# Probabilities of four attention steps turned by VectorE blocks and 16 SBUF transfers instead of TensorE; h turned through DRAM and normalised by ScalarE

### What does this kernel compute?

```python
h = relu(layernorm(x))                       # over the last axis
q, k, v = h @ Wq + bq, h @ Wk + bk, h @ Wv + bv   # 8 heads of 64
scores = q @ k.T / 8 + (1 - adj) * -1e9
attn = softmax(scores)                       # 256 x 256 for each head
x = x + (attn @ v) @ Wo + bo
h = relu(layernorm(x))
x = x + (adj @ h) @ W1 + b1
```

### Which lines change?

The probabilities of steps 12, 16, 20 and 24 (the first step of batches 3 to 6) are no longer turned by TensorE. VectorE transposes their 32x32 blocks (`blocks_of`, two instructions of 128x512, placed before `omain_of`), SyncE issues 16 transfers from SBUF to SBUF, each of 32 rows of 1 KB (`turn_probabilities`), and ScalarE and VectorE make the high and low parts from the tile that has been put together, in SBUF (`pT_hi_of_turned` stands in ScalarE's program before the exponentials of the next step). The layout of `prob` changes so that each block row is contiguous. For h of batches 4 to 7, ScalarE normalises with the relu in place of VectorE, and the 16 transfers become 4 to DRAM and, once they have landed, one back. Storing a batch and loading the next one move one step later, from c = 0 to c = 1. `attended_late` returns False throughout and has no effect.

```diff
--- before.py
+++ after.py
...
-        h_blocks = sb("h_blocks", [P, DC, NT, P])
-        h_turned = h[:, :, :].rearrange("p t d -> p (t d)").rearrange("p (k n) -> p k n", n=N)
+        QUADS = P // QUAD
+        h_blocks = sb("h_blocks", [P, QUADS, DC, NT, QUAD])
+        h_turned = h[:, :, :].rearrange("p t d -> p (t d)").rearrange("p (a k t j) -> p a k t j", a=QUADS, k=DC, t=NT)
+        h_aside = nc.dram_tensor("h_aside", (QUADS, QUAD, QUADS, DC * NT * QUAD), F32).ap()
...
-        prob = sb("prob", [P, 2, NT, N])
+        prob = sb("prob", [P, 2, NT, NT, P])
...
+        def in_blocks(tile):
+            return tile.rearrange("p k (s e c j) -> p (k s) e c j", s=2, e=2, j=QUAD)
+
+        prob_blocks, prob_turned = in_blocks(stage[:, 0, 2:4, :]), in_blocks(stage[:, 1, 2:4, :])
...
+        TURNED_BY_DMA = tuple(range(12, LAST - 4, 4))
...
+        def by_dma(g):
+
+            return g in TURNED_BY_DMA
...
+        def attended_late(g):
+
+            return False
...
+        def in_quarters(tile):
+
+            return tile.rearrange("p m (t a j) -> p (m t) a j", t=NT, j=QUAD)
+
+        def h_chunks(part):
+
+            return h_turned[:, :, chunks_of(part), :, :].rearrange("p a k t j -> p (k t) a j")
...
-                    for q in range(QUADS):
-                        source = h_blocks[a * QUAD:(a + 1) * QUAD, :, :, q * QUAD:(q + 1) * QUAD].rearrange("p k t j -> p (k t) j")
-                        to = h_turned[q * QUAD:(q + 1) * QUAD, :, :].rearrange("p k (t m) -> p (k t) m", t=NT)[:, :, a * QUAD:(a + 1) * QUAD]
-                        sp.dma_start(to, source).then_inc(h_turned_ready, 16)
+                    sp.dma_start(h_aside[:, :, a, :].rearrange("q r x -> r q x"),
+                                 h_blocks[a * QUAD:(a + 1) * QUAD, :, :, :, :].rearrange("p q k t j -> p q (k t j)")).then_inc(h_aside_ready, 16)
+                sp.wait_ge(h_aside_ready, (n - FIRST_BY_BLOCKS + 1) * QUADS * 16)
+                sp.dma_start(h_turned.rearrange("p a k t j -> p (a k t j)"), h_aside.rearrange("q r a x -> (q r) (a x)")).then_inc(h_turned_ready, 16)
...
+            def turn_probabilities(g):
+
+                k = TURNED_BY_DMA.index(g)
+                if k > 0:
+                    sp.wait_ge(pT_hi_done, (TURNED_BY_DMA[k - 1] + 1) * 2)
+                    sp.wait_ge(pT_ready, (TURNED_BY_DMA[k - 1] + 1) * 2)
+                else:
+                    for piece in (2, 3):
+                        sp.wait_ge(w_lo["w1"][piece], 1)
+                sp.wait_ge(prob_blocks_ready, k * 2 + 2)
+                for q in range(QUADS):
+                    for a in range(QUADS):
+                        sp.dma_start(prob_turned[q * QUAD:(q + 1) * QUAD, a, :, :, :].rearrange("p e c j -> p (e c j)"),
+                                     prob_blocks[a * QUAD:(a + 1) * QUAD, q, :, :, :].rearrange("p e c j -> p (e c j)")).then_inc(prob_turned_ready, 16)
...
+                if c == 1 and i >= 3:
+                    store_out(i - 3)
+                if by_dma(g):
+                    turn_probabilities(g)
                 if c == 3 and FIRST_BY_BLOCKS <= i + 2 < NB:
                     turn_blocks(i + 2)
-                if c == 0 and i >= 3:
-                    store_out(i - 3)
-                if c == 0 and i >= 3 and i - 3 + RING < NB:
+                if c == 1 and i >= 3 and i - 3 + RING < NB:
...
-                    pool.tensor_tensor(prob[:, e, :, :], prob[:, e, :, :],
-                                       rtotal[:, e * NT:(e + 1) * NT].unsqueeze(2).to_broadcast((P, NT, N)),
+                    pool.tensor_tensor(prob[:, e, :, :, :], prob[:, e, :, :, :],
+                                       rtotal[:, e * NT:(e + 1) * NT].unsqueeze(1).unsqueeze(3).to_broadcast((P, NT, NT, P)),
                                        ALU.mult).then_inc(prob_ready, 1)
...
-                    act.activation(hT[0][:, chunks_of(part), :], h_turned[:, chunks_of(part), :], ACT.Relu).then_inc(hi_done[kind], 1)
+                    act.activation(in_quarters(hT[0][:, chunks_of(part), :]), h_chunks(part), ACT.Copy).then_inc(hi_done[kind], 1)
...
+            def pT_hi_of_turned(g, e):
+                act.wait_ge(prob_turned_ready, turned_count(g))
+                act.wait_ge(attn_filled, g * 2)
+                act.activation(in_quarters(pT[0][:, e, :, :]), prob_turned[:, :, e, :, :].rearrange("p a c j -> p c a j"), ACT.Copy).then_inc(pT_hi_done, 1)
...
-                if g >= 1:
+                if g >= 1 and not by_dma(g - 1):
                     pT_hi(g - 1)
+                if by_dma(g - 1):
+                    for e in range(2):
+                        pT_hi_of_turned(g - 1, e)
...
-                        act.activation(prob[:, e, t, :], logit[:, e, t, :], ACT.Exp, bias=low[:, k:k + 1],
+                        act.activation(prob[:, e, :, t, :], logit[:, e, t, :].rearrange("p (m n) -> p m n", m=NT), ACT.Exp, bias=low[:, k:k + 1],
                                        scale=-1.0, accum_out=total[:, k:k + 1]).then_inc(exp_done, 1)
...
+                if c == 3 and FIRST_BY_BLOCKS <= i + 2 < NB:
+                    n = i + 2
+                    act.wait_ge(nm1_ready, (n - FIRST_BY_BLOCKS + 2) * NT)
+                    act.wait_ge(drained["ht"], n * 2)
+                    for t in range(NT):
+                        act.activation(h[:, t, :], xr[:, n % RING, t, :], ACT.Relu, bias=nm1[:, t:t + 1],
+                                       scale=rs1[:, t:t + 1]).then_inc(h_ready, 1)
...
+            def pT_lo_of_turned(g, e):
+                dve.wait_ge(pT_hi_done, g * 2 + e + 1)
+                dve.tensor_tensor(in_quarters(pT[1][:, e, :, :]), prob_turned[:, :, e, :, :].rearrange("p a c j -> p c a j"),
+                                  in_quarters(f32(pT[0][:, e, :, :])), ALU.subtract).then_inc(pT_ready, 1)
+
+            def blocks_of(g, e):
+                before = TURNED_BY_DMA.index(g) - 1
+                if before >= 0:
+                    dve.wait_ge(prob_turned_ready, turned_count(TURNED_BY_DMA[before]))
+                else:
+                    for k in (2, 3):
+                        dve.wait_ge(w_lo["wo"][k], 1)
+                dve.wait_ge(prob_ready, g * 2 + e + 1)
+                dve.transpose(prob_blocks[:, :, e, :, :].rearrange("p q c j -> p c q j"),
+                              prob[:, e, :, :, :].rearrange("p m t (q r) -> p (m t) q r", q=QUADS)).then_inc(prob_blocks_ready, 1)
...
                 logits(g, 0)
-                if g >= 1:
+                if g >= 1 and not by_dma(g - 1) and not by_dma(g):
                     pT_lo(g - 1, 0)
                     pT_lo(g - 1, 1)
                 logits(g, 1)
+                if by_dma(g - 1):
+                    pT_lo_of_turned(g - 1, 0)
+                elif by_dma(g):
+                    pT_lo(g - 1, 0)
...
                 row_sums(g, 0)
+                if by_dma(g - 1):
+                    pT_lo_of_turned(g - 1, 1)
+                elif by_dma(g):
+                    pT_lo(g - 1, 1)
...
+                if by_dma(g):
+                    for e in range(2):
+                        blocks_of(g, e)
...
-                    normalise(h, xr[:, n % RING, :, :], mv1, rs1, rs1_ready, h_ready, n)
                     if n > FIRST_BY_BLOCKS:
 
-                        dve.wait_ge(h_turned_ready, (n - FIRST_BY_BLOCKS) * QUADS * QUADS * 16)
+                        dve.wait_ge(h_turned_ready, (n - FIRST_BY_BLOCKS) * 16)
                     for t in range(NT):
                         dve.wait_ge(h_ready, n * NT + t + 1)
-                        dve.transpose(h_blocks[:, :, t, :], h[:, t, :].rearrange("p (k m) -> p k m", k=DC)).then_inc(h_blocks_ready, 1)
+                        dve.transpose(h_blocks[:, :, :, t, :].rearrange("p q k j -> p k q j"),
+                                      h[:, t, :].rearrange("p (k q j) -> p k q j", k=DC, q=QUADS)).then_inc(h_blocks_ready, 1)
...
+                    if by_dma(g):
+                        pe.wait_ge(omain_ready, g * 2)
                     pe.wait_ge(pT_ready, (g + 1) * 2)
...
             for g in range(1, LAST - 1):
                 i, c = divmod(g, PAIRS)
-                turn(g - 1)
+                if not by_dma(g - 1):
+                    turn(g - 1)
                 scores(g)
```

More of the change, by code:

```diff
@@ L203, in adjacency_layers @@
         h2_hi_done, h2_ready = sem("h2_hi_done"), sem("h2_ready")
-        h_blocks_ready, h_turned_ready = sem("h_blocks_ready"), sem("h_turned_ready")
+        h_blocks_ready, h_aside_ready, h_turned_ready = (sem(n) for n in ("h_blocks_ready", "h_aside_ready", "h_turned_ready"))
+        prob_blocks_ready = sem("prob_blocks_ready")
+        prob_turned_ready, prob_aside_ready = sem("prob_turned_ready"), sem("prob_aside_ready")
+        TURNED_BY_DMA = tuple(range(12, LAST - 4, 4))
         FIRST_BY_BLOCKS = 4
-        QUADS = P // QUAD
         def f32(ap):
@@ L215, in half_of, with turned_count, turned_by_pe @@
             return slice(e * HD, (e + 1) * HD)
+        def by_dma(g):
```

(32 more changed lines are left out.)

### Where does the old version spend its time?

How to read it: one execution, slowest core, us unless ns; L and a number is a source line. 1 busy time by engine, 2 the same in 40 slices (tenths; PEclk the granted TensorE clock), 3 DMA queues, 4 the chain that set the end, 5 groups by cost and what they waited for, 6 DMA issues and landing times.

```text
span 338.6 us, 10980 instructions; the slowest of 8 cores (337.6 to 338.6 us)
## 1 busy us (share of the span) xinstructions
PE 331.7 (98%) x4511; PEld 313.0 (92%) x4511; DVE 247.3 (73%) x700; ACT 222.2 (66%) x583; POOL 180.4 (53%) x213
## 2 busy tenths in 40 slices
PE   8899999999999999999999999999999999999996
PEld 7889999999999999999999999999999999999885
DVE  3787878688779864988469886698658763768663
ACT  2788877677877476674766658674766756775340
POOL 2174856665387726373294724765254642874341
PEclk9999999999999999999999999999999999999999
DMA  6978600000002023200240012400230001000103
GB/s 154 270 187 215 176 2 2 2 3 4 2 2 33 2 41 86 66 3 10 39 128 16 2 22 41 131 2 3 38 91 2 3 22 44 1 2 2 64 0 126
DMA packets 28362, 17.23 MB, mean 51 GB/s; under 512 B 18060, under 2 KB 22680, under 8 KB 28312
## 3 DMA queue, kind: packets, MB, share of 16 engines
q1 hardware_dynamic: 28152, 16.00, 18.4%
q0 software_dynamic: 160, 0.52, 0.9%
HBM read 10.23 MB, written 4.19 MB: 43 GB/s over the span
## 4 chain that ended last, share of the span: by engine, by line
PE 86%; DVE 4%; SPq 3%; DMA 2%; ACT 2%; issue 1%; POOL 1%; POOLq 0%; ACTq 0%; DVEq 0%
PE dense L912 37%; PE dense L856 24%; PE probT L1017 9%; PE score L998 7%; PE probT L980 4%; DMA xr<-L_gnn_Wv 2%; PE dense L1136 2%; SPq L259 1%; PE score L1136 1%; PE dense L1153 1%; DVE hT_lo L599 1%; SPq L269 1%; DVE pT_lo L599 1%; ACT prob L553 1%; PE score L835 0%
## 5 line engine op out<-in xcount | busy, mean ns | idle before, releaser
L402 POOL TENSOR_TENSOR prob<-prob,rtotal 128x512 f32<-128x512 f32 x64 | 65.8, 1042 | 71.1 <-DVE rtotal L672 71.0
L553 ACT ACTIVATE prob<-logit,low 128x256 f32<-128x256 f32 x128 | 64.3, 504 | 31.1 <-DVE low L725 30.4
L856 PE MATMUL dense<-hT_hi,wq_hi 64*128 64x256 f32 x208 | 58.3, 280 | 0.1
L856 PE MATMUL dense<-hT_hi,wk_hi 64*128 64x256 f32 x208 | 58.2, 280 | 0.0
L856 PE MATMUL dense<-hT_hi,wk_lo 64*128 64x256 f32 x208 | 57.8, 278 | 0.0
L856 PE MATMUL dense<-hT_hi,wq_lo 64*128 64x256 f32 x208 | 57.7, 278 | 0.0
L856 PE MATMUL dense<-hT_lo,wk_hi 64*128 64x256 f32 x208 | 57.6, 277 | 0.0
L856 PE MATMUL dense<-hT_lo,wq_hi 64*128 64x256 f32 x208 | 57.6, 277 | 0.0
L690 DVE SCALAR_TENSOR_TENSOR omain<-probT,bias_cols,orest 64x256 f32<-64x256 f32 x64 | 30.6, 478 | 32.1 <-ACT orest L495 30.9
L725 DVE CUSTOM_DVE_ANT_0 logit<-score,mask 128x256 f32<-128x256 f32 x128 | 48.4, 415 | 6.4 <-PE score L998 6.4
L361 POOL TENSOR_TENSOR oT_lo<-omain,oT_hi 128x256 fp32r<-128x256 f32 x32 | 23.7, 741 | 49.9 <-ACT oT_hi L499 49.9
(11 more groups left out here) (199 smaller groups left out, 1108.6 us busy)
## 6 DMA issues: line engine op xcount, KB each, us to landing
xr<-x SPq DMA_DIRECT2D x7, 512.0 KB, 4.3
out<-xr SPq DMA_DIRECT2D x7, 512.0 KB, 3.0
h<-h_blocks SPq DMA_DIRECT2D x64, 32.0 KB, 2.0
stage<-L_gnn_Wq SPq DMA_DIRECT2D x4, 256.0 KB, 6.3
stage<-L_gnn_Wk SPq DMA_DIRECT2D x4, 256.0 KB, 6.6
xr<-L_gnn_Wv SPq DMA_DIRECT2D x2, 512.0 KB, 7.8
stage<-L_gnn_Wo SPq DMA_DIRECT2D x4, 256.0 KB, 5.0
stage<-L_gnn_weight SPq DMA_DIRECT2D x4, 256.0 KB, 7.0
```

The source lines that it names most:

```text
L402: pool.tensor_tensor(prob[:, e, :, :], prob[:, e, :, :], rtotal[:, e * NT:(e + 1) * NT].unsqueeze(2).to_broadcast((P, NT, N)), ALU.mult).t ...
L553: act.activation(prob[:, e, t, :], logit[:, e, t, :], ACT.Exp, bias=low[:, k:k + 1], scale=-1.0, accum_out=total[:, k:k + 1]).then_inc(exp ...
L856: mm = pe.matmul(accs[part][:, 0:N], (wq, wk)[part][s][own, k, cols(c)], hT_of(n // PAIRS)[m][own, k, :], start=(phase == 0 and k == 0 and ...
```

### How fast was the old version?

| what | before |
|---|---|
| time, median of 3 runs (range) | 339.87 us (339.87 to 343.17) |
| span of the profiled execution, slowest core | 338.6 us |
| TensorE busy (matmul) | 331.7 us, 98% |
| VectorE, ScalarE, GpSimd busy | 247.3, 222.2, 180.4 us (73, 66, 53%) |
| share of TensorE in the chain that ended last | 86%, of it 4% the transposes of L980 |
| granted TensorE clock, slowest core | 1.000 |
| high part of turned probabilities, L490, x64 | 603 ns each |
| low part of turned probabilities, L599, x64 | 681 ns each |
| output piece of 128 KB in 128 rows of 1 KB, L323 | 345 ns of SyncE's queue to issue (median of 3) |

### Faster or slower?

The edit cost 11.9% of the run time.

The changed kernel takes 381.42 us (median of 4 runs, 380.27 to 381.89) against 341.41 us of the kernel before in the same comparison (339.87 to 343.17): about 40 us or 12% slower. The ratio is 1.1192 (95% interval 1.1153 to 1.1231); it is not quite the quotient of the two medians, because it leaves out executions in which one die was slowed, here the one of 381.89 us. The forecast was 349 us.

The account below looks back on a forecast made before the run. TensorE, busy 98% of the span, was taken as the bound. A start about 1.2 us later, the saving counted, plus 1 us through ScalarE made 2.2 us in each of four steps, about +9 us: 349 us, range 341 to 358.

Parts of the forecast that it names:

- What bounds the kernel: TensorE, busy 98% of the span; in the changed steps whatever it is spared is gained and whatever it waits is lost.
- The gain: Four turns of 16 transposes leave TensorE, 0.66 us each: at most 2.6 us off, under 1%.
- The issue of the transfers: SyncE issues 16 transfers of the probabilities one after another, at 0.38 us each with a gap: 6.1 us.
- this case, 0.61 us each: SyncE's 16 issues at 0.61 us each: a loss of about 5 us a step, 360 us in all; no chance given.
- the blocks were whole: VectorE's block transpose of the second head's probabilities, 0.68 us, was to end at 125.2 us.
- the landing: After SyncE's issues, landing takes 2.0 us more, so the turned tile is whole at about 133.3 us.
- From the landed tile to the attention product: Two high parts of 0.60 us and the last low part of about 0.7 follow the tile, ending at 135.2.
- When the attention product is due: It began at 134.04, without the turn at 133.4; now about 1.2 us later than before, saving counted.
- The after-effect through ScalarE: ScalarE stands at the transfers before its exponentials; attention rests and high parts come late: 1 us more a step.
- The part on h: h's route through DRAM and its normalisation on ScalarE have slack on both sides: given nothing.

### Why was the prediction wrong?

The direction was right (slower by over 1%, chance 0.74), the size was not: 349 us was forecast with a range of 341 to 358, and the kernel takes 381.4.

**What bounds the kernel.** That a wait of TensorE in these steps is lost in full held: the waits at full clock were found again in the time.

**The gain.** The four turns were put at 0.66 us each, 2.6 us in all. Nothing contradicts it: with only 4 of the 16 transfers issued, the kernel took 343.1 us, which is the time before (340.2), less 2.6, plus the 4.9 us of waits of its trace, within 0.6 us. No run measured the gain alone.

**The issue of the transfers, the first step that failed.** I took 0.38 us each with its gap, 6.1 us in all, from an output store with rows of 1 KB, because I put the 0.61 us of h's transfers down to their 128 B pieces. With 1 KB rows the SBUF-to-SBUF transfers cost SyncE 0.591 us each (median) and 10.59 us for 16. The better row was the transfer of the same kind, from SBUF to SBUF on 32 partitions, not the one with the same row length. The prediction named this case, 0.61 us each, with 360 us, and yet ended its range at 358; its own terms give more, 2.2 + 16 x 0.23 = 5.9 us a step and about 363 us. With TensorE's holes filled with matmuls that nobody reads, so that the clock stayed up, the kernel took 364.8 us, so even without the clock the time lies outside the range. That the two lie close is partly luck: the blocks were whole 1.0 us earlier than I said (124.16 for 125.2) and the landing added 1.3 us behind the last issue in place of 2.0, which hid part of the misses below. What makes such a transfer cost 0.59 us was not isolated; the changed kernel's 128 KB transfers of h to DRAM, from 32 partitions too, took 0.44.

**From the landed tile to the attention product.** I summed two high parts and the last low part, 1.9 us. The trace has 3.06 us (136.18 to 139.24): between the two low parts VectorE waits for exponentials that stand behind the high parts on ScalarE. The diff showed this order. With only 4 of the 16 transfers issued, when GpSimd works at the same time, the second low part itself took 1.70 us in place of 0.67.

**When the attention product is due.** I took 134.04 us from the rows of the kernel before. That row is the second phase of the product; the first began at 133.07 by the same timeline:

```profile
133.07 0.23 PEld L1017 LDWEIGHTS probT<-pT_hi,v 64*128 64x128 f32 x2
```

By these rows the slack was 1.0 us shorter than I said.

**The after-effect through ScalarE.** I allowed 1 us a step for attention rests and high parts that come late. The trace of the changed kernel has no such wait: outside the four holes TensorE is idle for 6.6 us in all (379.4 - 355.1 - 17.7), against 6.9 us before. At most it is in the 1.8 us that stay unaccounted for with the holes filled, under 0.5 us a step.

**The clock, the step that was missing.** The sum held TensorE's speed fixed, without a reason. In the changed kernel the granted clock fell from 1.00 to 0.50 inside the holes (2 to 5 us into the first one, by core) and came back 3 to 6 us after its end, and on six cores it was 0.81 between the holes, from about 147 us until after 300. With dummy matmuls in the holes, and the same transfers and waits, the clock was 1.000 on all cores and the time 364.8 in place of 381.4 us: 16.6 of the 41 us are the clock's. Core 7, which never had the 0.81, ended at 368.7 us, core 4, which had it, at 379.4. The Trainium skill says ("TensorE: Matmul & The Clock Gate", Part 1) that idleness takes TensorE to half rate and work releases it; the trace agrees, on core 4 with 0.50 in the hole and 1.00 from 144 us. The same part names a clock of 13/16 under a peak-current limit, set for a whole die; 0.81 is that number, but here cores 4 and 5 had it while 6 and 7 of the same die didn't.

**The part on h.** It was given nothing, and rightly: with it kept and all probabilities turned by TensorE again, the kernel took 340.18 us against 340.19 before.

The main cause of the 41 us (381.4 against the 340.2 us of the kernel before beside these runs): SyncE issues 16 transfers one after another in 10.6 us, which makes TensorE, busy 98% before, stand still four times, for up to 5.8 us on core 4 and 6.4 on core 7. That is worth 24.6 us at full clock with the gain already counted, and the clock that falls through it costs 16.6 us more. With 4 of the 16 transfers 38 us of the 41 were gone. Open is what brings on the 0.81. What part of the 16.6 us it has can be estimated from the cores that were spared it: cores 6 and 7 had only the fall to 0.50 and ended at 371.6 and 368.7 us, against 361.5 and 360.9 us with the holes filled, so 8 to 10 us go with the fall to 0.50 and the rest, 7 to 9 us, with the 0.81. No run took either away alone.

### What carries over to other kernels?

Price a chain of transfers by the queue's time for the same kind of transfer (here SBUF to SBUF on 32 partitions: 0.59 us, not the 0.345 us of a store), times their number, and compare the landing with the first instruction of the consumer, following each engine's program order to it. A wait forecast for a TensorE that is busy all the time isn't only its own length: look for rows of the clock after idle stretches, and give the chance that it falls a place in the range. A rival that the prediction prices itself belongs inside its range, or needs a reason why not. Where such a wait can't be avoided, work in the hole that nobody reads kept the clock up here and was worth 16.6 us.

### What did the runs show of the hardware that I had not expected?

- An SBUF-to-SBUF transfer on 32 partitions took SyncE 0.59 us to issue with 1 KB rows and 0.61 us with 128 B pieces; a 128 KB store in 1 KB rows took 0.345 us, and a 128 KB transfer from 32 partitions to DRAM 0.44 us.
- With 10 of the 16 transfers, after holes of 2.1 to 2.4 us on core 3, the clock fell to 0.50 in two cases of four, and only once TensorE was at work again; over the 8 cores it fell at the end of a hole or behind it in 13 of 32 cases.
- All 8 cores ran TensorE 98% busy at 0.999 to 1.000 for the whole of 339 us, and 97% busy with the holes filled for 363 us. In the profiled executions the clock of 0.81 appeared only in the kernel with the long holes, on six cores of eight, and there it did not take a whole die.
- A VectorE subtraction of 128x512 with both inputs in SBUF took 0.80 and 1.70 us, one after the other, beside GpSimd's work on SBUF, and 0.67 us without it.
